# Last block of a Winograd-style convolution: other PSUM banks, the residual added on VectorE, output stored row by row

### What does this kernel compute?

```python
def _gn(v, G=32, eps=1e-5):
    ...
def _L0_conv_ref(x, W, b):
    alpha = _compute_alpha(W)
    w_q = alpha * _ternary(W)
    y = jax.lax.conv_general_dilated(x, w_q, window_strides=(1, 1), padding='SAME', ...)
    return jax.nn.relu(y + b)
x = x + _L0_conv_ref(_gn(x), L0_conv_W, L0_conv_b)
```

### What does the change do?

For the last block alone (k = 63):

- VectorE writes the seeds into the two banks of products 3 and 1, which ScalarE has copied out by then, and no longer waits for the relu of block 62.
- TensorE signals after product 0 and again after product 5.
- ScalarE applies relu to rows 1 and 2 together as before, then to row 0 and to row 3 by themselves.
- VectorE adds x to rows 1 and 2, to row 0 and to row 3, from the copy of x that still lies in SBUF. GpSimd issues no adding DMA for this block.
- SyncE stores rows 1 and 2, then row 0, then row 3, in three DMAs in place of one. They stand behind the store of block 62 in its program.

```diff
 def store(k):
     c, image, j = place_of(k)
     slot = k % YSLOTS
+    if k == BLOCKS - 1:
+        rows_out = out[c, :, image, j].rearrange("p (r e) -> p r e", r=TILE)
+        sp.wait_ge(inner_added, 1)
+        sp.dma_start(rows_out[:, 1:3], Y[:, slot, 1:3]).then_inc(stored[slot], 16)
+        for n, r in enumerate((0, TILE - 1)):
+            sp.wait_ge(outer_added, n + 1)
+            sp.dma_start(rows_out[:, r], Y[:, slot, r]).then_inc(stored[slot], 16)
+        return
     sp.wait_ge(added[slot], 16 * (k // YSLOTS + 1))
...
 # gpsimd, the adding DMAs
-for k in range(BLOCKS):
+for k in range(BLOCKS - 1):
...
 # scalar
+def relu_last_outer():
+    k = BLOCKS - 1
+    c = k % 2
+    for n, (bank, r) in enumerate(((B_M31, 0), (B_M31 + 1, TILE - 1))):
+        act.wait_ge(m0_done if n == 0 else m05_done, 1 if n == 0 else BLOCKS)
+        act.activation(Y[:, k % YSLOTS, r], PS[:, bank, 0:NPOS], ACT.Relu, bias=bias[:, c:c + 1],
+                       scale=alpha[:, :]).then_inc(outer_relu_made, 1)
...
 relu_inner(BLOCKS - 1)
-relu_outer(BLOCKS - 1)
+relu_last_outer()
...
 # vector, serve(k)
-if k:
+y0, y3 = B_Y0, B_Y3
+if k == BLOCKS - 1:
+    y0, y3 = B_M31, B_M31 + 1
+elif k:
     dve.wait_ge(relu_made, k)
 else:
     dve.wait_ge(banks_open, 1)
-dve.tensor_tensor(PS[:, B_Y0, 0:NPOS], p, s, ALU.add)
-dve.scalar_tensor_tensor(PS[:, B_Y3, 0:NPOS], q, 8.0, d,
+dve.tensor_tensor(PS[:, y0, 0:NPOS], p, s, ALU.add)
+dve.scalar_tensor_tensor(PS[:, y3, 0:NPOS], q, 8.0, d,
                          ALU.mult, ALU.add).then_inc(seeds_made, 1)
...
 # vector, behind the last serve(k)
+k = BLOCKS - 1
+c, image, j = place_of(k)
+x_rows, y_rows = X[:, (HALVES * image + c) % XSLOTS, j], Y[:, k % YSLOTS]
+dve.wait_ge(inner_relu_made, 1)
+dve.tensor_tensor(y_rows[:, 1:3], y_rows[:, 1:3], x_rows[:, 1:3], ALU.add).then_inc(inner_added, 1)
+for n, r in enumerate((0, TILE - 1)):
+    dve.wait_ge(outer_relu_made, n + 1)
+    dve.tensor_tensor(y_rows[:, r], y_rows[:, r], x_rows[:, r], ALU.add).then_inc(outer_added, 1)
...
 # tensor, outer(k)
 pe.wait_ge(seeds_made, k + 1)
+if k == BLOCKS - 1:
+    product(k, 0, B_M31, False).then_inc(m0_done, 1)
+    product(k, 5, B_M31 + 1, False).then_inc(m05_done, 1)
+    return
```

More of the change, by code:

```diff
@@ L164, in build @@
         stored = [sem(f"stored{i}") for i in range(YSLOTS)]
+        m0_done = sem("m0_done")
+        inner_relu_made = sem("inner_relu_made")
+        outer_relu_made = sem("outer_relu_made")
+        inner_added = sem("inner_added")
+        outer_added = sem("outer_added")
         block = ctx.enter_context(nc.Block())
@@ L239, in _ @@
             for slot in range(YSLOTS):
-                sp.wait_ge(stored[slot], 16 * len(range(slot, BLOCKS, YSLOTS)))
+                parts = 2 if slot == (BLOCKS - 1) % YSLOTS else 0
+                sp.wait_ge(stored[slot], 16 * (len(range(slot, BLOCKS, YSLOTS)) + parts))
         @block.gpsimd
@@ L385, in relu_inner @@
                 rows = Y[:, k % YSLOTS, 1:3]
-                act.activation(rows, rows, ACT.Relu, bias=bias[:, c:c + 1], scale=alpha[:, :])
+                ins = act.activation(rows, rows, ACT.Relu, bias=bias[:, c:c + 1], scale=alpha[:, :])
+                if k == BLOCKS - 1:
+                    ins.then_inc(inner_relu_made, 1)
+            def relu_last_outer():
[5 more added lines that the diff above has]
+                                   scale=alpha[:, :]).then_inc(outer_relu_made, 1)
             def relu_outer(k):
```

### What did one profiled run look like?

One profiled execution on the slowest core, in us unless ns is written; L12 is line 12 of the kernel. 1 busy time (PEld: TensorE's weight loads), 2 busy tenths in 40 slices (PEclk: granted clock), 3 DMA queues, 4 the chain that ended last, 5 costly groups with the idle time before them and its releaser, 6 DMA issues.

```text
span 865.0 us, 11867 instructions
## 1 busy us (share of the span) xinstructions
PE 793.5 (92%) x4755; PEld 468.3 (54%) x4755; DVE 765.6 (89%) x878; ACT 556.6 (64%) x650; POOL 60.4 (7%) x82
## 2 busy tenths in 40 slices
PE   3053999999999999999999999999999999999993
PEld 1022555556565655556565655556565655555551
DVE  4996999999999999999999999999999999997330
ACT  5677767667766667667776667667776667443221
POOL 1000000000000000000000000000000000000000
PEclk9997999999999999999999999999999999999997
DMA  8023467777776766777777767777877767555566
GB/s 332 0 85 131 121 175 197 210 204 219 191 218 189 211 170 186 206 203 216 196 214 204 207 165 196 198 201 210 224 186 210 205 173 193 115 132 134 145 147 151
DMA packets 23671, 157.27 MB, mean 182 GB/s; under 512 B 2752, under 2 KB 2752, under 8 KB 19520
## 3 DMA queue, kind: packets, MB, share of 16 engines
q0 software_dynamic: 9216, 51.38, 33.6%
q1 hardware_dynamic: 14400, 105.13, 31.6%
HBM read 105.12 MB, written 51.38 MB: 181 GB/s over the span
## 4 chain that ended last, share of the span: by engine, by line
PE 89%; DVE 7%; issue 2%; DMA 1%; ACT 1%; POOLq 0%; POOL 0%; SPq 0%; DVEq 0%; ACTq 0%
PE PS L772 87%; PE PS L749 1%; DMA Z<-w 1%; DVE Z L603 1%; DVE Y L484 1%; DVE GB L553 1%; DVE GB L562 0%; DVE U L595 0%; DVE filt L481 0%; DVE U L585 0%; DVE U L588 0%; DVE U L599 0%; DVE U L475 0%; DVE U L582 0%; ACT unread L322 0%
## 5 line engine op out<-in xcount | busy, mean ns | idle before, releaser
L772 PE MATMUL PS<-Z,filt 128*128 128x392 f16 x4608 | 777.3, 331 | 27.1 <-DVE Z L603 15.5
L772 PEld LDWEIGHTS PS<-Z,filt 128*128 128x128 f16 x4608 | 450.1, 98 | 346.1 <-issue 22.1
L603 DVE SCALAR_TENSOR_TENSOR Z<-U,scale,Z 128x3136 f16<-128x3136 f32 (+1 forms) x66 | 168.9, 2586 | 1.7 <-ACT Z L358 1.7
L391 ACT ACTIVATE Y<-PS,bias,alpha 128x784 f32<-128x784 f32 x64 | 64.3, 1005 | 161.8 <-PE PS L772 161.7
L358 ACT ACTIVATE Z<-U,scale 128x3136 f16<-128x3136 f32 (+1 forms) x66 | 141.2, 2186 | 12.3 <-DVE U L599 5.7
L379 ACT ACTIVATE M<-PS 128x784 f32<-128x784 f32 x64 | 52.3, 816 | 98.2 <-PE PS L772 98.2
L275 POOL DMA_DIRECT2D Y<-x x64 | 55.4, 866 | 774.2 <-ACT Y L391 762.4
L322 ACT ACTIVATE unread<-X,neg_mean 128x1568 f32<-128x1568 f32 x64 | 102.2, 1597 | 3.3 <-ACT unread L322 0.4
L305 ACT ACTIVATE X<-X 128x3136 f32<-128x3136 f32 x32 | 89.9, 2809 | 0.0
L629 DVE TENSOR_TENSOR PS_sum<-M,PS 128x784 f32<-128x784 f32 x64 | 61.7, 964 | 23.7 <-PE PS L772 23.7
L386 ACT ACTIVATE Y<-Y,bias,alpha 128x784 f32<-128x784 f32 x64 | 66.1, 1033 | 0.4 <-DVE Y L637 0.4
(11 more groups left out here) (84 smaller groups left out, 267.0 us busy)
## 6 DMA issues: line engine op xcount, KB each, us to landing
X<-x SPq DMA_DIRECT2D x32, 1568.0 KB, 7.6
Y<-x POOLq DMA_DIRECT2D x64, 784.0 KB, 6.9
out<-Y SPq DMA_DIRECT2D x64, 784.0 KB, 3.4
Z<-w SPq DMA_DIRECT2D x3, 768.0 KB, 6.4
bias<-b SPq DMA_DIRECT2D x1, 1.0 KB, 16.9
```

What stands on the lines that cost most here:

```text
L391: act.activation(Y[:, k % YSLOTS, 0:TILE:TILE - 1], PS[:, B_Y0:B_Y3 + 1, 0:NPOS], ACT.Relu, bias=bias[:, c:c + 1], scale=alpha[:, :]).then ...
L603: dve.scalar_tensor_tensor(z_rows(slot, 1, h, places), U[:, from_places], scale[:, u // 2 % 2, h:h + 1], z_rows(slot, 0, h, places), ALU.m ...
L772: ins = pe.matmul(PS[:, bank, 0:NPOS], filt[:, i, kw, half, c * P:(c + 1) * P], Z[:, slot, part, half, PLACE[i], first + kw * TILES:first ...
```

### What were the times without the change?

| | |
|---|---|
| median of 3 runs | 866.13 us (866.1 to 866.59) |
| profiled execution, its own time | 866.8 us |
| its span in the profile | 865.0 us |
| TensorE busy | 793.5 us, 92% |
| VectorE busy | 765.6 us, 89% |
| ScalarE busy | 556.6 us, 64% |
| DMA, mean over the span | 182 GB/s |

### Did it help?

Faster: a run takes 0.67% less time than it did.

| | before | with the change |
|---|---|---|
| first comparison, median | 866.12 us (865.8 to 866.59, 6 runs) | 860.54 us (859.68 to 860.96, 6 runs) |
| second comparison, the change run once more | 866.41 us (9 runs) | 860.37 us (5 runs) |
| profiled execution, its own time and span | 866.8 us, 865.0 us | 859.93 us, 858.0 us |

The ratio is 0.9933 with a 95% interval of 0.9921 to 0.9946 in the first comparison, and 0.993 (0.9916 to 0.9943) in the second: 5.6 and 6.0 us less.

A forecast was written before the change was run, and what follows sets the result against it. Block 62's adding transfer and the bytes behind it were taken to set the end: 852.79 + 3.65 + 2.06 + 0.3 = 858.8, 6.2 us earlier, so 866.13 - 6.2 = 859.9 us, range 858.6 to 861.5.

The forecast's parts named there:

- TensorE's 2.19 us wait for the seeds goes, but lies off the path: Last block: seeds no longer wait for block 62's relu; TensorE ends at about 848.5 or 850.6, without setting the end.
- The last adding transfer goes: End of kernel: the change removes block 63's adding transfer, issued at 853.96 with its store at 861.35.
- Rows 1 and 2, row 0 and row 3 treated and stored one after the other: Last block: two half-size steps of about 0.6 us make the last row ready by 850 or 852.
- The end is set by block 62's adding transfer: End of kernel: block 62's adding transfer, untouched, holds its store until 852.79; it and the bytes behind set the end.
- From the issue of block 62's store to the end: Last stores: 3.65 us for one store, 2.06 for a second 803 KB at 389 GB/s, 0.3 added; end at 858.8.
- 0.3 for shorter rows: Last stores: 0.3 us added for shorter rows and more issues, the author's own estimate.
- the forecast's way to no gain: Last four stores don't overlap, each pays its whole 3.4 us landing: 866.7, or about 867.8 us measured; same 0.03.
- SyncE's order holds the last stores back: End of kernel: SyncE issues in order, and block 62's store waits for its adding transfer until 852.79.
- My expectation for that run, no gain: Swapped last stores: they delay block 62's adding transfer 2 us, time within 0.4 us of the change; held 7 in 10.

### Why was the prediction right?

The forecast was 859.9 us, 6.2 less than before. Measured were 860.54 us in the first comparison (5.6 less) and 860.37 in the second (6.0 less). Direction, cause and size held.

The main cause of the gain is that the last block no longer pays an adding transfer with everything behind it. Before, block 63's adding transfer was issued at 853.96 and its store at 861.35, 7.4 us later, for a span that ended at 865.0. With x added on VectorE from the copy in SBUF, block 63's stores go out right behind that of block 62, from 852.56 on. The tail, from the last relu of block 62 (the block before the last, 63) to the end, fell from 20.35 to 13.92 us.

Point by point:

- *TensorE's 2.19 us wait for the seeds goes, but lies off the path.* Right, for the change as a whole. TensorE ended near 848.1 (848.5 forecast). With the wait put back alone and the rest of the change kept, the kernel took 859.93 us and its tail 13.91 us: the same within the noise. The last row was then ready at 852.6, and the first store of that block could not go out before 853.5.
- *The last adding transfer goes.* Right, and without it less than half of the gain is left. The change of the two PSUM banks alone, which takes away TensorE's wait and keeps the adding transfer, took 863.73 us against 866.31: 2.6 us less. So TensorE's earlier end has a worth of its own as long as the last adding transfer starts with it, and none once that transfer is gone. The transfer began 3.8 us earlier, but took 8.0 us against 7.4, and the store of block 62 took 6.9 us to land, since next to nothing of it moved while the adding transfer did. A kernel with the VectorE add and neither the banks nor the rows was not run; each of the two was undone by itself. That the VectorE add gives the whole gain alone is therefore argued and not measured.
- *Rows 1 and 2, row 0 and row 3 treated and stored one after the other.* The forecast gave this no gain of its own. Right: with one relu, one add and one store for the whole block the kernel took 860.17 us, tail 13.69 us. That block was ready whole at 852.2 and its turn to be stored came at 853.8, so it gained nothing by being ready in parts.
- *The end is set by block 62's adding transfer.* Right, and this is the largest number of the study. With block 62's x added on VectorE too, the kernel took 855.17 us and the tail fell by another 5.3 us, to 8.62. What sets the end of that kernel is open: its last row was ready 3.25 us before the end, which would fit TensorE, but its DMA engines were full from 850.5 to 854.5 us with the stores of both blocks, which began with block 62's at 849.63.
- *From the issue of block 62's store to the end: 3.65 us for one store, 2.06 for the second 803 KB (784 KB of 1024 bytes) and 0.3 for shorter rows.* 6.0 us forecast, 858.0 - 852.19 = 5.8 measured, so about 0.1 was left of the 0.3. The stores overlapped; the forecast's way to no gain, four stores that each pay their whole landing, did not come. The data ran at about 400 GB/s, as in a single store.
- *SyncE's order holds the last stores back.* Right, but the order itself is worth less than the wait behind it. With the last two blocks' stores swapped the kernel took 858.69 us beside 860.37. The stores issued from 847 on moved no data before the adding transfer was nearly done at 851; the Trainium skill says in "DMA: Bandwidth & Descriptors", section "Issuing engines are not separate DMA queues", that DMAs from all issuers run on the same 16 engines, and the trace agrees in so far as GpSimd's transfer took 96.3% of the 16 engines from 848 to 851 us and SyncE's stores 80.8% from 851 to 856. The gain of 1.7 us is mostly the pause of 1.5 us in which, with the change, the DMA engines had been idle between the adding transfer's last byte and the first byte of the stores. My expectation for that run, no gain, was wrong.

The traces of before and after differ by 7.0 us in span and the medians by 5.6 and 6.0. Of the 7.0, 0.6 us are start-up: the threshold of the weights is computed at 12.68 us in one and 12.12 in the other.

### What carries over to other kernels?

When the last blocks of a kernel wait for a transfer, look at which transfer holds the queue of stores, not at which engine ends last: here 2 us of TensorE's wait were worth nothing while block 62's adding transfer held the stores, and taking that transfer away was worth 5.3 us more. A residual that still lies in SBUF is cheaper to add on VectorE at the end (0.57 us a row, 1.79 us a block) than by a DMA (6.8 to 8.0 us to landing). In the middle of the kernel it was not tried; over the whole span VectorE is 89% busy. Compare the ends of two traces from a common event near the end, since start-up and noise ahead of it can be as large as the effect: that event stood anywhere from 844.08 to 846.78 us here.

### What did the runs show of the hardware?

- Plain stores from SyncE moved next to nothing while an adding transfer from GpSimd was in full course. With the last two blocks' stores swapped, 784 KB of stores issued from 847.06 on moved nothing between 848 and 851 us, when the adding transfer's queue used 96.3% of the DMA engines; the store of 392 KB took 6.1 us to land in place of 3.9. Only from 851 to 852 us, when the adding transfer ran out, did both move (48.4% and 44.0% of the engines). In the kernel with the bank change alone the stores' queue had 1.6% of the engines from 853 to 857 us and the adding one 89.5%. The Trainium skill, "DMA: Bandwidth & Descriptors", section "Queues, rings and completion order", says that each DMA engine takes turns between its queues, a packet at a time. These two stretches show no such taking of turns, and the adding transfer was delayed by 0.3 us only; here the measurement decides. Why it is so stays open.
- In its full course an adding transfer moved at about half the rate of plain stores: 213 to 226 GB/s from 849 to 851 us against 383 to 433 from 853 to 857, with the DMA engines full in both, in the trace of the change. Its first 2 us were slower still, 107 and 169 GB/s.
- The same gap in TensorE's work, 2.19 us, was followed by the low clock in one kernel and not in another: the 24 products behind it took 5.83 us before the change (granted clock 0.50, 1.2 GHz, in the window from 848 to 849 us) and 4.15 us with the change's new banks alone undone (granted clock 1.00, 2.4 GHz, in the same window).
- Relu out of PSUM over 392 elements takes 0.68 us, over 784 elements 1.00 us: two halves cost about 0.35 us more than the whole.
